# A nearest-neighbour search on one core: loops unrolled, results left where they are written, two chunks' column terms sent together, the degree steps spread out

### What is the reference?

```
def lap_mul(A, x):
    d = 1 / sqrt(sum(A, -1)); return d[:, None] * (A @ (d[:, None] * x))
z  = leaky_relu(lap_mul(A, x) @ W1 + b1, 0.1)
sq = sum(z * z, -1)
d2 = max(sq[:, None] + sq[None, :] - 2 * (z @ z.T), 0)
S  = exp(-sqrt(d2 + 1e-10) / 2)
S  = where(rank of S in its row < 4, S, 0)       # the 4 nearest nodes
out = layernorm(x + lap_mul(S + A, x) @ W2 + b2)
```

### Which lines change?

- The loops of the search stage over the 64 blocks are unrolled on TensorE, VectorE, ScalarE and GpSimd. TensorE takes the stationary blocks straight from `z_h` and `z_l`; ScalarE's two staging copies a block are gone.
- MAX8 and FIND_INDEX8 write into arrays with 8 places for every block, and readers use the first four. The copies into `best` and `near`, and a one-element copy ahead of MAX8 (`gate`), are gone.
- The column terms of two chunks (four matmuls) are sent one after the other ahead of the inner products of both, and the two chunks' pieces follow behind both. The column terms now wait until every earlier chunk is copied. ScalarE makes its pieces two at a time behind two copies.
- The degree steps after 8 blocks are spread over the next blocks; the scaling of `x` moves from VectorE to GpSimd.

```diff
@@ -30,6 +30,8 @@
     LAG = PER + 4
     BEHIND = (BLOCKS - LAG) // 2
     PIECES = 8
+    PB = PIECES // HALF
+    PCOLS = SB // PB
         neg_half_sq = at("neg_half_sq", E + (HCOLS + 2 * SB) * WORD, [P, N // 4], bf16)
-        z_stage_h = at("z_stage_h", E + (HCOLS + 3 * SB) * WORD, [P, 2, P], fp32r)
-        z_stage_l = at("z_stage_l", E + (HCOLS + 3 * SB + 2 * P) * WORD, [P, 2, P], fp32r)
         y2_h = at("y2_h", 6 * ROWS, [P, 2, HALF * F], fp32r)
-        upper_pieces = [at("upper_piece0", 6 * ROWS + SB * WORD, [P, BANK], fp32r),
-                        at("upper_piece1", 6 * ROWS + (SB + BANK) * WORD, [P, BANK], fp32r),
-                        at("upper_piece2", E + (HCOLS + 3 * SB + 4 * P) * WORD, [P, BANK], fp32r),
-                        sb("upper_piece3", [P, BANK], fp32r)]
+        upper_pieces = [at(f"upper_piece{i}", (6 * ROWS + SB * WORD if i < 2 else E + (HCOLS + 3 * SB) * WORD)
+                           + i % 2 * PCOLS * WORD, [P, PCOLS], fp32r) for i in range(4)]
+        UP = len(upper_pieces)
         sq = sb("sq", [P, BLOCKS])
-        best = sb("best", [P, BLOCKS, K])
-        sim = best
-        near = sb("near", [P, BLOCKS, K], u32)
+        top = sb("top", [P, BLOCKS, 8])
+        top_at = sb("top_at", [P, BLOCKS, 8], u32)
+        best = sim = top[:, :, 0:K]
+        near = top_at[:, :, 0:K]
         small = sb("small", [P, 4, PER])
         dist = sb("dist", [P, 2, PER, K])
-        top = sb("top", [P, 2, 8])
-        top_at = sb("top_at", [P, 2, 8], u32)
-        gate = sb("gate", [P, 1])
+
+            def scale_x(g):
+                pool.wait_ge(s_xg, g * 16 + 16)
+                pool.wait_ge(s_deg, g * 3 + 3)
+                v = x_y2[:, :].rearrange("p (b f) -> p b f", f=F)
+                nc.gpsimd.tensor_tensor(v, v, d2[:, g * PER:(g + 1) * PER].unsqueeze(2).to_broadcast([P, PER, F]),
...
 
+            scale_x(0)
             lower_y2(0, 0)
             lower_y2(0, 1)
-            lower_pieces(0)
-            with pool.Fori(1, EARLY) as gg:
-                with pool.Fori(1, PERIOD) as w:
-                    lower_pieces(w + (gg - 1) * PERIOD)
-                lower_y2(gg, 0)
-                lower_pieces(gg * PERIOD)
-                lower_y2(gg, 1)
-            with pool.Fori((EARLY - 1) * PERIOD + 1, 2 * BEHIND) as w:
+            for w in range(2 * BEHIND):
+                if w > 0 and w % PERIOD == 0:
+                    lower_y2(w // PERIOD, 0)
                 lower_pieces(w)
-
-            pool.wait_ge(s_kept, 2 * BLOCKS)
+                if w > 0 and w % PERIOD == 0:
+                    lower_y2(w // PERIOD, 1)
+                if w % PER == PER - 1:
+                    scale_x(w // PER + 1)
+
+            scale_x(SUPERS - 1)
+            pool.wait_ge(s_at, BLOCKS)
 
-            def stage_z(t, p):
-                nc.scalar.copy(z_stage_h[:, p, :], z_h[:, ds(t * P, P)].bitcast(fp32))
-                nc.scalar.copy(z_stage_l[:, p, :], z_l[:, ds(t * P, P)].bitcast(fp32)).then_inc(s_zst, 1)
-
-            def search(t, p, first=False, w=None, y2=None, last=False):
-                if not first:
-                    act.wait_ge(s_at, t - 1)
-                for c in range(PER):
-                    act.wait_ge(s_chunk, t * PER + c + 1)
-                    nc.scalar.copy(scores[p][:, c * SB:(c + 1) * SB],
-                                   score_ps[:, (c % 2) * SB:(c % 2 + 1) * SB]).then_inc(s_evac, 1)
-                    if c == 1 and not last:
-                        stage_z(t + 1, 1 - p)
-                    if w is not None and not (last and c >= PIECES - 2):
-                        upper_piece(w + (c + 2) // PIECES, (c + 2) % PIECES)
-                    if y2 is not None and c == PIECES // 2:
-                        upper_y2(*y2)
-
-            def searches(w, y2=None, last=False):
-                for p in range(2):
-                    search(w + LAG + p, p, w=w + p, y2=y2 if p else None, last=last and p == 1)
-
...
-            similarities(SUPERS - 1)
+            def search(t):
+                if t >= 2:
+                    act.wait_ge(s_at, t - 1)
+                w, g = t - LAG, t // PER - 1
+                for q in range(PER // 2):
+                    for c in (2 * q, 2 * q + 1):
+                        act.wait_ge(s_chunk, t * PER + c + 1)
+                        nc.scalar.copy(scores[t % 2][:, c * SB:(c + 1) * SB],
+                                       score_ps[:, c % 2 * SB:(c % 2 + 1) * SB]).then_inc(s_evac, 1)
+                    if w >= 0:
+                        for i in range(w * PIECES + q * PB + PB, w * PIECES + q * PB + 2 * PB):
+                            if i < 2 * BEHIND * PIECES:
+                                upper_piece(i // PIECES, i % PIECES)
+                    if q == 2 and w > 0 and w % PERIOD == PERIOD - 1 and w + 1 < 2 * BEHIND:
+                        upper_y2(w // PERIOD + 1, 0)
+                    if q == 2 and w > 0 and w % PERIOD == 0:
+                        upper_y2(w // PERIOD, 1)
+                    if g >= 0 and t % PER == 1 and q == 1:
+                        distance_root(g)
+                    if g >= 0 and t % PER == 1 and q == 2:
+                        similarity(g)
+                    if g >= 0 and t % PER == 2 and q == 2:
+                        degree_root(g)
+
+            for t in range(BLOCKS):
+                if t == LAG:
+                    upper_y2(0, 0)
+                    upper_y2(0, 1)
+                    for i in range(PB):
+                        upper_piece(0, i)
+                search(t)
+            distance_root(SUPERS - 1)
+            similarity(SUPERS - 1)
+            degree_root(SUPERS - 1)
 
-            def search(t, p):
+            def top_values(t):
                 dve.wait_ge(s_evac, t * PER + PER)
-                nc.vector.tensor_copy(gate[:, 0:1], ones[:, :])
-                nc.vector.max(top[:, p, :], scores[p][:, :]).then_inc(s_top, 1)
+                nc.vector.max(top[:, t, :], scores[t % 2][:, :]).then_inc(s_top, 1)
+
+            def top_places(t):
                 dve.wait_ge(s_top, t + 1)
-                nc.vector.tensor_copy(best[:, ds(t, 1), :].rearrange("p a k -> p (a k)"),
-                                      top[:, p, 0:K]).then_inc(s_kept, 1)
-                nc.vector.max_index(top_at[:, p, :], top[:, p, :], scores[p][:, :]).then_inc(s_at, 1)
-                dve.wait_ge(s_at, t + 1)
-                nc.vector.tensor_copy(near[:, ds(t, 1), :].rearrange("p a k -> p (a k)"),
-                                      top_at[:, p, 0:K]).then_inc(s_kept, 1)
+                nc.vector.max_index(top_at[:, t, :], top[:, t, :], scores[t % 2][:, :]).then_inc(s_at, 1)

 
-            def new_degrees(g, kept):
-                at = ds(g * PER, PER)
-                dve.wait_ge(s_kept, kept)
-
+            def squared_distances(g):
+                at = slice(g * PER, (g + 1) * PER)
                 nc.vector.scalar_tensor_tensor(dist[:, 0], best[:, at, :], -2.0,
                                                sq[:, at].unsqueeze(2).to_broadcast([P, PER, K]),
                                                ALU.mult, ALU.add).then_inc(s_dist, 1)
+
+            def positive_distances(g):
                 dve.wait_ge(s_dist, g * 2 + 1)
                 nc.vector.tensor_scalar(dist[:, 0], dist[:, 0], 0.0, EPS_DIST, ALU.max, ALU.add).then_inc(s_dist, 1)
+
+            def keep_similarities(g):
                 dve.wait_ge(s_exp, g * 2 + 2)
                 nc.vector.tensor_reduce(small[:, 3, :], dist[:, 1], X, ALU.add).then_inc(s_deg, 1)
-                nc.vector.tensor_copy(sim[:, at, :], dist[:, 1])
-                dve.wait_ge(s_deg, g * 4 + 1)
-                nc.vector.tensor_tensor(small[:, 0, :], small[:, 3, :], row_sum[:, at], ALU.add).then_inc(s_deg, 1)
+                nc.vector.tensor_copy(sim[:, g * PER:(g + 1) * PER, :], dist[:, 1])
+
+            def degrees(g):
+                dve.wait_ge(s_deg, g * 3 + 1)
+                nc.vector.tensor_tensor(small[:, 0, :], small[:, 3, :], row_sum[:, g * PER:(g + 1) * PER],
+                                        ALU.add).then_inc(s_deg, 1)
+
+            def inverse_roots(g):
                 dve.wait_ge(s_deg_root, g + 1)
-                nc.vector.reciprocal(small[:, 2, :], small[:, 1, :]).then_inc(s_deg, 1)
-                dve.wait_ge(s_deg, g * 4 + 3)
-                nc.vector.tensor_copy(d2[:, at], small[:, 2, :]).then_inc(s_deg, 1)
-                dve.wait_ge(s_xg, g * 16 + 16)
-                v = x_y2[:, :].rearrange("p (b f) -> p b f", f=F)
-                nc.vector.tensor_tensor(v, v, small[:, 2, :].unsqueeze(2).to_broadcast([P, PER, F]),
-                                        ALU.mult).then_inc(s_y2, 1)
-
...
+
+            for t in range(BLOCKS):
+                g, r = t // PER - 1, t % PER
+                top_values(t)
+                if g >= 0 and r == 0:
+                    positive_distances(g)
+                if g >= 0 and r == 1:
+                    degrees(g)
```

(176 more changed lines are left out.)

### Where does the old version spend its time?

How to read it: one execution, slowest core, us unless ns; L and a number is a source line. 1 busy time by engine, 2 the same in 40 slices (tenths; PEclk the granted TensorE clock), 3 DMA queues, 4 the chain that set the end, 5 groups by cost and what they waited for, 6 DMA issues and landing times.

```text
span 3022.7 us, 27505 instructions
## 1 busy us (share of the span) xinstructions
PE 2717.9 (90%) x9604; PEld 1609.7 (53%) x9604; DVE 2286.4 (76%) x988; ACT 1037.2 (34%) x1272; POOL 812.2 (27%) x702
## 2 busy tenths in 40 slices
PE   0246789999999988889999999999999989999998
PEld 0123334444687765546666666666666644444444
DVE  5888888765688777999898999999998950445334
ACT  0000000000566664455666666666666620000000
POOL 0000000000000000005454544555544515775510
PEclk9867899999999999999999999999999999999999
DMA  9999999887689960013333433333333369998984
GB/s 403 389 389 389 406 410 399 331 302 278 247 331 361 349 243 9 0 49 93 102 116 100 124 98 111 105 111 113 102 115 103 121 262 345 360 365 334 341 333 154
DMA packets 95454, 702.14 MB, mean 232 GB/s; under 512 B 12716, under 2 KB 26076, under 8 KB 61980
## 3 DMA queue, kind: packets, MB, share of 16 engines
q1 hardware_dynamic: 85884, 680.13, 59.9%
q0 software_dynamic: 9504, 21.22, 2.2%
HBM read 692.83 MB, written 8.47 MB: 232 GB/s over the span
## 4 chain that ended last, share of the span: by engine, by line
PE 56%; DVE 7%; DMA 2%; SPq 0%; ACT 0%; issue 0%; POOL 0%; DVEq 0%; ACTq 0%
PE score_ps L1032 23%; PE prod_ps L911 16%; PE prod_ps L1049 10%; PE score_ps L1024 5%; DVE top_at L754 3%; DVE top L750 3%; PE prod_ps L979 2%; DMA late_ring<-adj_tiles 1%; PE score_ps L1092 0%; PE score_ps L1083 0%; DMA whole_ring<-adj_tiles 0%; DMA y_rows<-x_y 0%; SPq L376 0%; PE score_ps L970 0%; DVE lower_ring L694 0%
## 5 line engine op out<-in xcount | busy, mean ns | idle before, releaser
L428 POOL TENSOR_TENSOR lower_quarters<-quarters,upper_piece 128x512 fp32r<-128x512 f32 x416 | 538.8, 1295 | 532.0 <-ACT upper_piece L534 531.0
L911 PE MATMUL prod_ps<-ring,y 128*128 128x512 f32 x1152 | 522.0, 616 | 112.1 <-DMA ring<-adj_tiles 90.9
L634 DVE TENSOR_TENSOR col_acc<-col_acc,ring 128x4096 f32<-128x4096 f32 x112 | 495.6, 4425 | 120.7 <-DMA ring<-adj_tiles 119.9
L911 PE MATMUL prod_ps<-late_ring,y_late 128*128 128x512 f32 x1024 | 443.7, 594 | 3.4 <-DMA late_ring<-adj_tiles 3.4
L911 PEld LDWEIGHTS prod_ps<-ring,y 128*128 128x128 f32 x1152 | 227.0, 198 | 400.3 <-issue 378.5
L1032 PE MATMUL score_ps<-z_h,z_stage_h 128*128 128x512 f32 x1024 | 378.8, 451 | 0.0
L550 ACT COPY scores_odd<-score_ps 128x1024 f32<-128x1024 f32 x256 | 258.9, 1013 | 266.1 <-PE score_ps L1032 236.2
L550 ACT COPY scores_even<-score_ps 128x1024 f32<-128x1024 f32 x256 | 258.8, 1013 | 251.1 <-PE score_ps L1032 235.9
L1032 PE MATMUL score_ps<-z_l,z_stage_h 128*128 128x512 f32 x1024 | 324.4, 398 | 0.0
L911 PEld LDWEIGHTS prod_ps<-late_ring,y_late 128*128 128x128 f32 x1024 | 194.0, 191 | 243.0 <-issue 241.6
L1032 PE MATMUL score_ps<-z_h,z_stage_l 128*128 128x512 f32 x1024 | 320.3, 394 | 0.0
(11 more groups left out here) (118 smaller groups left out, 2415.3 us busy)
## 6 DMA issues: line engine op xcount, KB each, us to landing
ring<-adj_tiles SPq DMA_DIRECT2D x128, 2048.0 KB, 9.7
late_ring<-adj_tiles SPq DMA_DIRECT2D x76, 2048.0 KB, 9.0
whole_ring<-adj_tiles SPq DMA_DIRECT2D x56, 2048.0 KB, 8.5
quarters<-adj_tiles SPq DMA_DIRECT2D x208, 512.0 KB, 4.0
x_y<-x_part SPq DMA_DIRECT2D x12, 512.0 KB, 3.6
y<-x_part SPq DMA_DIRECT2D x1, 4096.0 KB, 14.3
work<-d_row POOLq DMA_DIRECT2D x8, 512.0 KB, 7.9
y_rows<-x_y SPq DMA_DIRECT2D x8, 512.0 KB, 5.4
```

Source lines behind the costliest of these rows:

```text
L428: nc.gpsimd.tensor_tensor(lower_quarters[:, b, at_c], quarters[:, b, at_c], upper_pieces[i % 4][:, :].bitcast(fp32), ALU.subtract).then_in ...
L634: nc.vector.tensor_tensor(col_acc[:, :], col_acc[:, :], ring_slot(n, h), ALU.add).then_inc(s_summed, 1)
L911: last = nc.tensor.matmul(prod_ps[:, ds((m % 2) * SB + c * BANK, BANK)], stationary(b), moving(b * SB + c * BANK), start=start and b == 0, ...
```

### How long did it take before?

| what | page of the profile |
| --- | --- |
| TensorE matmuls, busy | 2717.9 us, 90% |
| VectorE busy | 2286.4 us, 76% |
| ScalarE busy | 1037.2 us, 34% |
| GpSimd busy | 812.2 us, 27% |
| MAX8, mean of one (64 of them) | about 8.68 us |
| FIND_INDEX8, mean of one (64 of them) | about 8.68 us |
| copy of a score chunk by ScalarE, mean of one (512) | 1.013 us |
| share of the chain that ended last: score products L1032 | 23% |
| share of the chain: column terms L1024 | 5% |
| share of the chain: pieces L1049 | 10% |

### Did it help?

The kernel now needs 3.9% less time.

| | median us | range us | ratio to the kernel before (95% interval) |
| --- | --- | --- | --- |
| before, beside the change | 3025.56 | 3022.47 to 3032.18 | 1 |
| after | 2910.72 | 2901.78 to 2913.44 | 0.9612 (0.9586 to 0.9639) |

What follows compares the result with a forecast made beforehand. From block 12 on the prediction took TensorE to bound the search, VectorE close behind. From 3027 us it took 78 off for 52 blocks and added 6 for the first 12: 2955 us, range 2925 to 2992 us.

Steps and rivals of the forecast that it cites:

- TensorE binds, with VectorE close behind: From block 12 on: TensorE busy 20.6 us a block before, VectorE 19.0; after the change 18.8 and about 18.2.
- four column terms run side by side as two do: Ahead of two chunks' products: four column terms cost what two do, so one such cost in two goes.
- the price of a pair of column terms, 0.45 us: TensorE, blocks with pieces: a pair costs 0.4 to 0.5 us a chunk; four times 0.45 saves 1.8 us a block.
- the allowance of 0.3 us a block for the close coupling of the engines and the degree steps: 52 blocks with pieces: two buffers and degree steps may stop both engines a little, so 19.1 us a block, not 18.8.
- 18.2 were forecast: VectorE's work a block after losing the copies and the scaling of x: about 18.2 us, from 19.0.
- the forecast 78: 52 blocks with pieces: 1.5 us less for each block, 78 us off in all.
- The forecast's own starting figure, 20.6 us a block: TensorE before the change, from block 12 on: busy all 1072 us, taken as 20.6 us for each of 52 blocks.
- the first 12 blocks: Search blocks without pieces: TensorE gains 12 times 1.8 us, waits 48 times about 1.1 us, needs some 228 us; 6 us lost.
- the forecast 72: Whole kernel: the gain forecast, 78 us off with pieces and 6 us lost in the first 12 blocks.
- the wait for the copies is covered by six piece matmuls: Blocks with pieces: the 1.01 us copy hides behind six piece matmuls of about 1.4 us.

### Why the time fell by 115 us, more than forecast

**The main cause.** TensorE bound the 52 blocks that carry pieces of the second product (between 1400 and 2400 us the chain of the kernel before ran over TensorE alone), and the change halved what the column terms, the small three-row matmuls ahead of a chunk's products, cost it. Sent by two, the column terms of each chunk add 0.53 us to TensorE's time; sent by four for two chunks they add the same 0.53 us once. TensorE's time for two chunks falls from 5.18 to 4.65 us, 2.13 us a block and 111 us in 52 blocks, of 113.7 us that this stretch lost. Undoing this alone in the changed kernel, two column terms ahead of each chunk again with their former wait, took it from 2910.72 to 3004.03 us, and its 52 blocks from 975.5 to 1082.5.

**That TensorE binds, with VectorE close behind: right.** With the column terms by two but all the rest changed, VectorE waited 2 us in each block and only 21 us of the gain were left. In the other direction, the four column terms alone in the old kernel gave 2961.89 us: VectorE, at 18.97 us a block and 5.6 us more wherever the degree steps stood together, then led the chain. The parts make 21 and 63 us alone and 115 us together, because each lowers one of two engines that stand close to each other.

**What gives VectorE its room.** Mainly, as far as the runs tell, the degree steps (every 8 blocks the kept scores become similarities and degrees), spread over other blocks. From the old kernel with the four column terms alone to the full change the 52 blocks lost 49.7 us. With the dropped copies put back in the changed kernel, 0.93 us a block, they took 983.8 us in place of 975.5: the copies make 8.3 of the 49.7 us, as VectorE idled 0.6 us a block, and the kernel's 2916.53 us are not told apart from 2910.72 by the intervals. The other 41 us belong to the degree steps together with the unrolled loops and the staging copies, which no run takes apart; the trace shows 5.6 us at the degree steps every 8 blocks where they stand together, some 33 us.

**That four column terms run side by side as two do: right.** The next product starts 0.32 us after four as after two. With all of them in one of the four groups of rows (`grp` in the code) it started 0.96 us after, and the kernel took 3127.64 us. The Trainium skill, "TensorE: Matmul & The Clock Gate", section "Why this matters for your kernels", says that small matmuls in distinct row groups run concurrently and gives 3.07 times for four; 0.96 to 0.32 us, 3.0 times, agrees.

**Wrong: the price of a pair of column terms, 0.45 us.** This term of the forecast was too small by 0.08 us. It was taken as the 0.32 us up to the first product and the longer step behind that product. The rows of the timeline also hold a slower way in: the column terms start 0.32 us after the last piece, where one piece follows another in 0.23. The sum is 0.09 + 0.32 + (0.57 - 0.46) = 0.52 us, and the step of two chunks fell by 0.53. Four times 0.08 us in 52 blocks are 17 us. The Trainium skill, "TensorEngine Tiling (Array Packing)", section "Key Properties", says that a change of tiling mode drains TensorE. The trace agrees that going over costs time on both sides, 0.09 us in and 0.11 us out; that a drain is the reason no run here shows. The rows of the weight loads hold another candidate: the load for the first product starts with that product (1139.71 us), where the next load starts 0.23 us ahead of its product (1140.05 for 1140.28). No run tries the two against each other.

**Wrong: the allowance of 0.3 us a block for the close coupling of the engines and the degree steps.** It came to 16 us and was taken from no row. TensorE's steady 18.61 us a block was reached: in the 52 blocks it was busy 958.74 of 959 us, and VectorE's work was 18.0 us a block, where 18.2 were forecast. Some 3 us more the kernel before lost beyond its steady step: 1089.2 us before are 20.95 a block, 0.2 over the steady 20.74, against 18.76 and 18.61 after. These three make the 36 us by which 113.7 exceeds the forecast 78. All three erred to the same side, so nothing in them cancelled. The forecast's own starting figure, 20.6 us a block, was a misreading: it divided a window of 1072 us by 52, though the 52 blocks run on beyond it (19.0 us for VectorE likewise). It did not matter, since the gain was reckoned as a difference.

**Wrong in sign, small: the first 12 blocks.** There no pieces cover the new wait for the copy. TensorE was forecast to need 197 us of work less 22, and 53 us of waits, 228 us in all and 6 us more than before; the blocks took 219.7 us after 221.0. The waits came as forecast, 1.10 us for each two chunks and 53 us in all. The work was mis-sized: it fell to 165.6 us, by 31 and not by 22. Of these, 48 times 0.53 us are 25, the price above. The other 6 us go with the granted clock of the stretch, 0.99 after 0.95; no run separates them. VectorE, which bound these blocks before, had to become shorter as well for them to end earlier: with the column terms by two and all the rest changed they took 212.1 us, so the wait costs some 8 us against that. With the 36 us above, these 7 make up the 43 us between the forecast 72 and the measured 115.

**That the wait for the copies is covered by six piece matmuls: right.** The second copy ended 0.24 us before the next column terms started, and these followed the last piece by 0.32 us with the wait as without it. The last stage is unchanged, 572.2 and 571.5 us. The 6.9 us by which the search began earlier in the profiled execution are not put down to the change: three other kernels with the same first stage as the changed one began it at 1138.7 to 1138.9 us, between the 1133.35 after and the 1140.25 before.

### What carries over to other kernels?

A small matmul that breaks a stream of full ones is priced from the last full one ahead of it to the second one behind it, not by its own length; send such matmuls together, in different row groups, and pay the way in and out once. Where two engines stand within a few per cent of each other, shorten both: here either part alone gave at most 63 of 115 us. Short steps that hang on another engine belong behind independent work: of the 5.6 us that the degree steps cost together, 2.9 were waits for ScalarE, and spread out they are hidden.

### What did the runs show of the hardware that was not expected?

The granted clock in the first 12 blocks depended on how the column terms lay. TensorE waited 1.10 us for the copy in every two chunks both ways. With the column terms in four row groups the clock was 1.00 (2.4 GHz) between 1200 and 1300 us; with all in one row group, so that four three-row matmuls ran one after another for 1.03 us behind each wait, it was 0.76, a mix of 1.2 and 2.4 GHz, although TensorE was busy for more of the time (83.4 against 74.6 us of 100). It went back to 1.00 once pieces filled the wait. All four executions with one row group show a lower clock over the whole span, 0.945 to 0.946 against 0.965 to 0.968. Why the clock fell was not tried further.

A copy of four numbers by VectorE took 0.17 us in the kernel before up to 1350 us, where GpSimd did nothing yet in the search. With the copies put back in the changed kernel, those that began while GpSimd was idle took 0.15 to 0.17 us, and those that fell into one of its subtractions 0.5 us on the average and up to 1.15.
